# Down products of an expert layer in three f16 products, with the parts made by GpSimd

**Profile.** One profiled execution on the slowest core, in us unless ns is written; L12 is line 12 of the kernel. 1 busy time (PEld: TensorE's weight loads), 2 busy tenths in 40 slices (PEclk: granted clock), 3 DMA queues, 4 the chain that ended last, 5 costly groups with the idle time before them and its releaser, 6 DMA issues.

```text
span 204.9 us, 8075 instructions; the slowest of 8 cores (200.2 to 204.9 us)
## 1 busy us (share of the span) xinstructions
PE 186.6 (91%) x3439; PEld 133.5 (65%) x3439; DVE 146.3 (71%) x387; ACT 149.3 (73%) x253; POOL 99.3 (48%) x110
## 2 busy tenths in 40 slices
PE   8779987789979599998999999999999999999994
PEld 8646523325446367675776777666666689999994
DVE  0887579888899759897898988715132578777673
ACT  2378998998988949875768777688877856554661
POOL 8610776598999999999999800000000031400000
PEclk9999999999999969999999999999999999999999
DMA  5993869537023744644482663533420000000000
GB/s 145 251 312 146 133 200 146 68 102 205 5 67 90 203 136 96 167 81 166 132 200 82 158 155 96 119 106 113 120 84 6 0 5 0 5 0 16 2 3 13
DMA packets 15780, 21.17 MB, mean 103 GB/s; under 512 B 3328, under 2 KB 9856, under 8 KB 15360
## 3 DMA queue, kind: packets, MB, share of 16 engines
q1 hardware_dynamic: 15600, 20.45, 39.3%
q10 hardware_dynamic: 144, 0.21, 0.6%
HBM read 14.69 MB, written 4.39 MB: 93 GB/s over the span
## 4 chain that ended last, share of the span: by engine, by line
PE 57%; DVE 19%; ACT 13%; issue 7%; DMA 2%; ACTq 0%; DVEq 0%
PE psO L1477 12%; DVE mx L986 10%; PE psS L1391 8%; PE psM L1560 7%; PE psS L1431 6%; PE psS L1546 5%; PE psM L1338 3%; ACT xn L799 3%; PE psS L1322 3%; DMA xs<-x 2%; DVE mx L973 2%; ACT prob L703 2%; PE psO L1546 2%; PE psS L1362 1%; PE psM L1546 1%
## 5 line engine op out<-in xcount | busy, mean ns | idle before, releaser
L799 ACT ACTIVATE xn<-psS 128x1024 f32<-128x1024 f32 x64 | 65.2, 1023 | 21.9 <-PE psS L1391 21.3
L986 DVE TENSOR_REDUCE mx<-psM 128x1 f32<-128x512 f32 x90 | 57.5, 683 | 8.1 <-PE psM L1338 7.0
L1338 PE MATMUL psM<-kst,qb 64*128 64x512 f16 x112 | 41.6, 388 | 5.4 <-DVE mx L973 2.8
L1477 PE MATMUL psO<-xn,V 128*17 128x128 f32 x1024 | 41.4, 277 | 1.1 <-issue 0.9
L1431 PE MATMUL psS<-qb,kst 64*128 64x128 f16 x512 | 36.5, 218 | 0.0
L1391 PE MATMUL psS<-acur,pst 48*128 48x64 f16 x768 | 30.8, 192 | 2.9 <-issue 2.2
L1391 PEld LDWEIGHTS psS<-acur,pst 48*128 48x128 f16 x768 | 21.0, 95 | 13.2 <-issue 10.4
L1477 PEld LDWEIGHTS psO<-xn,V 128*17 128x17 f32 x1024 | 22.8, 97 | 9.3 <-issue 3.2
L188 POOL TENSOR_TENSOR newton<-rstd 128x1 f32<-128x1 f32 x6 | 1.2, 193 | 54.4 <-DVE rstd L169 54.1
L1431 PEld LDWEIGHTS psS<-qb,kst 64*128 64x128 f16 x512 | 24.2, 95 | 0.1
L852 ACT ACTIVATE G<-psS,b1s 128x128 f32<-128x128 f32 x43 | 15.5, 367 | 10.3 <-DVE hid L1178 5.1
(11 more groups left out here) (219 smaller groups left out, 322.7 us busy)
## 6 DMA issues: line engine op xcount, KB each, us to landing
pst<-p_parts SPq DMA_DIRECT2D x12, 256.0 KB, 3.7
p_parts<-pp SPq DMA_DIRECT2D x6, 512.0 KB, 5.5
w1raw<-w SPq DMA_DIRECT2D x5, 512.0 KB, 10.8
pst<-w SPq DMA_DIRECT2D x4, 512.0 KB, 4.2
kst<-pst SPq DMA_DIRECT2D x12, 128.0 KB, 4.5
pst<-p_parts SPq DMA_DIRECT2D x12, 128.0 KB, 3.3
xs<-x SPq DMA_DIRECT2D x4, 256.0 KB, 5.3
p_parts<-pp SPq DMA_DIRECT2D x4, 256.0 KB, 3.1
```

Source lines behind the costliest of these rows:

```text
L799: nc.scalar.activation(ET[:, k % 2, :], psS[:, k % 2, :], ACT.Exp).then_inc(s["exps"], 1)
L986: nc.vector.reduce_max(mx[:, job.m:job.m + 1], max_banks[job.bank], AX_X).then_inc(s["mxused"], 1)
L1338: nc.tensor.matmul(out, qb[side, n, gr].rearrange("p z i -> p (z i)"), kst[side, gr, cols(c)], start=True, stop=True).then_inc(s["mxs"], 1)
L1477: ins = nc.tensor.matmul(psO[32 * r:32 * r + VW, a * P:(a + 1) * P], V[:, j, at, :], ET[:, k % 2, at * P:(at + 1) * P], start=j == 0 and a ...
```

**Starting point.**

- median of 3 runs: 206.79 us (205.2 to 207.2)
- profiled execution, own time: 206.67 us
- its slowest core (core 4), first to last instruction: 204.9 us
- spans of the 8 cores: 200.2 to 204.9 us
- granted TensorE clock, mean of each core: 0.991 to 1.000
- busy: PE, PE weight loads, DVE, ACT, POOL: 91%, 65%, 73%, 71% and 48% of the span

**Task.**

```python
x = x + attention(layernorm(x))
x = x + ffn(layernorm(x))

def ffn(x):                       # x: 2048 x 128, E = 8 experts, F = 512
    ...                           # router: expert_mask holds the weights of the best two experts
    output = jnp.zeros_like(x)
    for e in range(E):
        x12 = jnp.einsum('bsd,df->bsf', x, W1[e]) + b1[e]
        x1, x2 = jnp.split(x12, 2, axis=-1)
        g = x1 * gelu_kernel(x2)
        y = jnp.einsum('bsf,fd->bsd', g, W2[e]) + b2[e]
        output = output + y * expert_mask[:, :, e][:, :, None]
    return output
```

**Patch.** W2 is loaded into the raw buffers of W1 in four pieces of two experts, scaled by 64 and split by GpSimd into f16 high and low parts in the place where f32 W2 stood. The hidden values stay f32 from VectorE, in four buffers of an expert each in the memory of `ex`; GpSimd makes their high and low f16 parts, two blocks at a time (the last expert's in pieces of 2, 1 and 1 blocks), into four buffers too. `down` is three f16 products (high x high, high x low, low x high). It follows its up product by eight blocks. The two inverse roots of tile 1 stand in GpSimd's program between the pieces of the hidden values, ahead of those that hold the blocks 6 and 18. W1 is scaled by 8. `hid` of before is left as a raw buffer of W1.

```diff
--- before.py
+++ after.py
@@ -68,7 +68,8 @@
 XS_RAW = OWN_RAWS
 LN_EPS, ROUTER_EPS = 1e-5, 1e-6
 GELU_CUBE, GELU_SCALE = 0.044715, 0.7978845608028654
-WSCALE = 64.0
+WSCALE, W2_SCALE = 8.0, 64.0
+HIDDEN_KEPT = 4
 
 BH = H + HPS
 FIRST = [("ident", P), ("wkC", D), ("bkC", 1), ("bqS", GROUPS), ("qmask", 1), ("zmask", GH), ("relI", 3), ("relJ", 3), ("gateT", 2 * H), ("relb", 3),
@@ -273,9 +274,14 @@
 
         w1p = prob[:, :, :, :, :].rearrange("p t c r k -> p (t c r k)").bitcast(F16).rearrange(
             "p (e a n) -> p e a n", e=E, a=2)
-        w2s = pst[:, 1].rearrange("p b k -> p (b k)").bitcast(F32).rearrange("p (e n d) -> p e n d", e=E, n=FT)
+        w2p = pst[:, 1].rearrange("p b k -> p (b k)").rearrange("p (e a m) -> p e a m", e=E, a=2)
+        in_ex = ex[:, :, :, :, :].rearrange("p t a e n -> p (t a e n)")
+        hidp = in_ex[:, 0:HIDDEN_KEPT * F].bitcast(F16).rearrange("p (u a m) -> p u a m", u=HIDDEN_KEPT, a=2)
+        hidf = in_ex[:, HIDDEN_KEPT * F:].rearrange("p (u m) -> p u m", u=HIDDEN_KEPT)
         xs_tail, xT_tail = xs[:, T - 2 * F // D:, :].rearrange("p t d -> p (t d)"), xT[:, S - 2 * F:]
         hid_raw = hid[:, :, :, :].rearrange("p a n k -> p (a n k)")
+        w2_raws = [w1raw[:, (i + 1) % OWN_RAWS, :] for i in range(4)]
+        W2_FREE = (2, 3, 4, E)
         raws = [*(w1raw[:, i, :] for i in range(OWN_RAWS)), xs_tail, xT_tail, hid_raw, w1raw[:, 0, :]]
 
         names = ["first", "later", "bn", "rs", "xn", "xn_act", "tr", "xt", "kc", "kh", "kl", "units", "w_small", "w_q",
...
@@ -341,6 +347,14 @@
             t, e = divmod(rest, E)
             return t, e, ft, rest
 
+        def hidden_whole(to, lo, hi):
+
+            return hidf[:, to % HIDDEN_KEPT, lo * P:hi * P]
+
+        def hidden_part(to, part, lo, hi):
+
+            return hidp[:, to % HIDDEN_KEPT, part, lo * P:hi * P]
+
         def place(t, c):
 
             return 2 * half_of(t, c)
@@ -456,8 +470,10 @@
                         sp.wait_ge(s["scores"], 2 * T)
                     else:
                         sp.wait_ge(s["w2_in"], 16 * i)
+                    sp.wait_ge(s["w_lo"], W2_FREE[i])
                     some = slice(i * E // W2_PIECES, (i + 1) * E // W2_PIECES)
-                    sp.dma_start(w2s[:, some], w2[some].rearrange("e (n p) d -> p e n d", p=P)).then_inc(s["w2_in"], 16)
+                    sp.dma_start(w2_raws[i].rearrange("p (e n d) -> p e n d", e=E // W2_PIECES, n=FT),
+                                 w2[some].rearrange("e (n p) d -> p e n d", p=P)).then_inc(s["w2_in"], 16)
 
                 first_highs(0, 0, 0)
                 lows_behind(0, 0, 0)
@@ -658,8 +674,40 @@
                 pool.wait_ge(s["lo"], place(1, 1) + 2)
                 for e in range(3, E):
                     split_w1(e)
-                for roots in ("rs1", "hrs1"):
-                    improve_root_beside(nc, pool, s[roots], g, QT - 1)
+
+                def split_w2(i):
+
+                    raw = w2_raws[i]
+                    pool.wait_ge(s["w2_in"], 16 * (i + 1))
+                    nc.gpsimd.tensor_scalar(raw, raw, W2_SCALE, 1.0, ALU.mult, ALU.mult).then_inc(s["w2_sc"], 1)
+                    if i == 0:
+                        pool.wait_ge(s["scores"], 2 * T)
+                    pool.wait_ge(s["w2_sc"], i + 1)
+                    raw = raw.rearrange("p (e m) -> p e m", e=E // W2_PIECES)
+                    some = slice(i * E // W2_PIECES, (i + 1) * E // W2_PIECES)
+                    nc.gpsimd.tensor_copy(w2p[:, some, 0, :], raw).then_inc(s["w2_hi"], 1)
+                    pool.wait_ge(s["w2_hi"], i + 1)
+                    nc.gpsimd.tensor_tensor(w2p[:, some, 1, :], raw, w2p[:, some, 0, :], ALU.subtract).then_inc(s["w2_lo"], 1)
+
+                for i in range(W2_PIECES):
+                    split_w2(i)
+
+                def hidden_parts(i, to, lo, hi):
+
+                    pool.wait_ge(s["hd"], FT * to + hi)
+                    if to >= HIDDEN_KEPT:
+                        pool.wait_ge(s["yps"], to - HIDDEN_KEPT + 1)
+                    nc.gpsimd.tensor_copy(hidden_part(to, 0, lo, hi), hidden_whole(to, lo, hi)).then_inc(s["hid_hi"], 1)
+                    pool.wait_ge(s["hid_hi"], i + 1)
+                    nc.gpsimd.tensor_tensor(hidden_part(to, 1, lo, hi), hidden_whole(to, lo, hi), hidden_part(to, 0, lo, hi),
+                                            ALU.subtract).then_inc(s["hid_lo"], 1)
+
+                pool.wait_ge(s["scores"], 3 * T + JC)
+                beside = {PIECE_OF[LAST_AT[at] // 2]: roots for at, roots in (("token_root", "rs1"), ("router_root", "hrs1"))}
+                for i, (to, lo, hi) in enumerate(HIDDEN_PIECES):
+                    if i in beside:
+                        improve_root_beside(nc, pool, s[beside[i]], g, QT - 1)
+                    hidden_parts(i, to, lo, hi)
 
             @block.scalar
             def _(act):
@@ -1157,7 +1205,7 @@
                     dve.wait_ge(done, 12)
                     nc.vector.tensor_tensor(wts[:, t, :], a, chosen[:, t, :], ALU.mult).then_inc(s[f"w{t}"], 1)
                     dve.wait_ge(s[f"w{t}"], 1)
-                    nc.vector.tensor_scalar(down_wts[:, t, :], wts[:, t, :], 1.0 / WSCALE, None, ALU.mult).then_inc(s["wd"], 1)
+                    nc.vector.tensor_scalar(down_wts[:, t, :], wts[:, t, :], 1.0 / (WSCALE * W2_SCALE), None, ALU.mult).then_inc(s["wd"], 1)
 
                 def copy_weights(t):
                     dve.wait_ge(s["wT_ps"], t + 1)
@@ -1173,9 +1221,9 @@
                     t, e, ft, to = hidden(n)
                     dve.wait_ge(s["x1ps"], n + 1)
                     dve.wait_ge(s["gl"], n + 1)
-                    if ft == 0 and to >= 2:
-                        dve.wait_ge(s["yps"], to - 1)
-                    nc.vector.scalar_tensor_tensor(hid[:, to % 2, ft, :], banks[X1_BANKS[n % PACE]][:, 0:P],
+                    if to >= HIDDEN_KEPT and ft % 2 == 0:
+                        dve.wait_ge(s["hid_lo"], PIECE_OF[2 * (to - HIDDEN_KEPT) + ft // 2] + 1)
+                    nc.vector.scalar_tensor_tensor(hidden_whole(to, ft, ft + 1), banks[X1_BANKS[n % PACE]][:, 0:P],
                                                    b1s[:, e, ft:ft + 1], G[:, n % PACE, :], ALU.add,
                                                    ALU.mult).then_inc(s["hd"], 1)
 
@@ -1259,7 +1307,7 @@
                 dve.wait_ge(s["av"], STEPS)
                 dve.wait_ge(s["o_ps"], UNITS - 1)
                 nc.vector.tensor_copy(osb[:, :], psO[:, 0:VH * P]).then_inc(s["osb"], 1)
-                dve.wait_ge(s["w_lo"], XS_RAW + 3)
+                dve.wait_ge(s["scores"], 3 * T + JC)
                 for n in range(HIDDEN):
                     t, e, ft, to = hidden(n)
                     gated_hidden(n)
@@ -1268,8 +1316,9 @@
                         normalize(UNITS - 1)
                     if n in beside:
                         beside[n](last)
-                    if ft == FT - 2 and to > 0:
-                        gather(to - 1)
+                    if n in GATHER_AFTER:
+                        gather(GATHER_AFTER[n])
+                gather(QT * E - 2)
                 gather(QT * E - 1)
 
             @block.tensor
@@ -1550,15 +1599,19 @@
                 def down(to, ft):
 
                     t, e = divmod(to, E)
-                    pe.wait_ge(s["hd"], FT * to + ft + 1)
+                    for i, (whose, lo, hi) in enumerate(HIDDEN_PIECES):
+                        if whose == to and lo == ft:
+                            pe.wait_ge(s["hid_lo"], i + 1)
                     if t == 0 and e % (E // W2_PIECES) == 0 and ft == 0:
-                        pe.wait_ge(s["w2_in"], 16 * (e * W2_PIECES // E + 1))
+                        pe.wait_ge(s["w2_lo"], e * W2_PIECES // E + 1)
                     if to == 0 and ft == 0:
                         pe.wait_ge(s["b2_in"], 1)
                     if to > 0 and ft == 0:
                         pe.wait_ge(s["acc"], to)
-                    ins = nc.tensor.matmul(banks[SUM_BANK][:, 0:P], hid[:, to % 2, ft, :], w2s[:, e, ft, :],
-                                           start=ft == 0, stop=ft == FT - 1)
+                    here = slice(ft * P, (ft + 1) * P)
+                    for k, (part, wpart) in enumerate(((0, 0), (0, 1), (1, 0))):
+                        ins = nc.tensor.matmul(banks[SUM_BANK][:, 0:P], hidp[:, to % HIDDEN_KEPT, part, here],
+                                               w2p[:, e, wpart, here], start=ft == 0 and k == 0, stop=ft == FT - 1 and k == 2)
                     if ft == FT - 1:
                         ins.then_inc(s["yps"], 1)
 
@@ -1677,13 +1730,14 @@
                 for n in range(2, HIDDEN):
                     t, e, ft, to = hidden(n)
                     up(n)
-                    if to > 0:
-                        for part in DOWN_AT[ft]:
-                            down(to - 1, part)
+                    for half in DOWN_AFTER.get(n, ()):
+                        for part in range(2):
```

(25 more changed lines are left out.)

**Forecast.** TensorE bounds the last stretch before the change, GpSimd's queue after it: the end moves from 202.8 to near 206.6 us (+3.8), plus half a microsecond beside a busy VectorE. Forecast 211.0 us, between 208.0 and 214.5.

**Effect.** Slower: a run takes 5.1% more time than it did.

The changed kernel took 215.73 us (215.21 to 216.34) against 206.16 us: 1.051 times the time before, 95% interval 1.046 to 1.056. That lies above the range of the prediction. The times in this document are medians of all runs, while the ratios and their intervals leave out slow executions, in which the cores of a die show a lower clock, so a ratio is not the quotient of the two times beside it. The profiled execution took 216.17 us; its slowest core (core 5) spans 214.4 us.

What follows compares the result with a forecast made beforehand.

Steps and rivals of the forecast that it cites:

- the expert stage passes from TensorE to GpSimd and grows by about 4 us: Last 64 blocks: GpSimd's hidden parts at 0.56 us a block against TensorE's 0.51, plus two roots; +3.8 us.
- The two roots: In GpSimd's queue among the hidden parts: 3.2 us each, the first hardly movable since VectorE releases it.
- the forecast's terms: GpSimd's queue behind the first root: 28 two-block pieces 31.4 us, two of one block 1.5, second root 3.2.
- the lag of eight blocks: Between up and down products in the last stretch: feeds GpSimd without gaps but gives no speed.
- From GpSimd's last part to the last gather: End of the kernel: GpSimd ends near 206, last down product and gather near 206.6 against 202.8 us.
- the splits of W2 fall where GpSimd has been idle: GpSimd's splitting of W2 falls in its idle time; no time was added for it.
- half a microsecond for GpSimd beside a busy VectorE: Allowance added to the +3.8 us for GpSimd working beside a busy VectorE.
- three f16 products take 0.08 us a block off TensorE, 5 us in all: Down products in the last 64 blocks: 0.17 us instead of 0.25 a block, 5 us off TensorE.
- The strongest way to the other side: A 256-column piece under 0.9 us leaves TensorE's 0.51 us a block bounding; near 202.5 us; faster by over 1%: 7%.

**Why the prediction was wrong.**

The time rose by 9.6 us (206.16 to 215.73). Its main cause is in two nearly equal parts, both GpSimd's new work: its passes over W2 blocked small VectorE operations of a routing chain ahead of the expert stage (about 4 us), and its queue of hidden parts lengthens the expert stage (3.6 us, and 2 more on cores where TensorE's clock fell).

- **Forecast: the expert stage passes from TensorE to GpSimd and grows by about 4 us. Right in the main.** The estimate was 0.40 + 0.67 us for a piece of two blocks and 1.12 us from piece to piece; the trace shows 0.40, 0.67 and 1.09. The two roots took 3.2 us each. From the first root to its last part GpSimd's queue took 38.9 us on a core that kept its clock, and the forecast's terms give 39.3. The stage went from 43.8 us to 47.4 on the cores that kept their clock. With one down product instead of three, the one core that kept its clock took 46.3 us; with one turn instead of three in the roots, 4.3 us less in GpSimd's queue, the stage took 44.1. So GpSimd's queue counted most; 7 us less of TensorE's work were worth 1.1 us. One thing the forecast put at nothing: the lag of eight blocks between an up product and its down product. Of the 3.6 us, 1.7 lie between the first and the last gated hidden block (40.7 to 42.4 us) and 1.9 behind the last one (3.1 to 5.0). There the lag leaves two experts' sums with a gather each, 1.37 us apart, where one was left; GpSimd's last parts, 1.5 us, end at nearly the same time. From GpSimd's last part to the last gather the forecast took 0.6 us (206 to 206.6); it was 1.5 (208.49 to 209.97). The end also took 5.0 us where these parts were ready 0.8 us ahead of the last products; no run changed the lag.
- **Forecast: the splits of W2 fall where GpSimd has been idle, and so cost nothing. Wrong, and this is the step that failed.** The sum put the splits at nothing and held only half a microsecond for GpSimd beside a busy VectorE. GpSimd was idle there, but VectorE was not: the routing of tile 0, a chain of some thirty operations of about 0.2 us, runs there. Beside a GpSimd pass many of them took 1 to 2.2 us and ended with the pass, and VectorE's busy time between the last shift copy and the copy of the outputs rose from 8.7 to 15.6 us. TensorE waits for VectorE at two places there. The division of the attention's outputs stands behind the blocked operations in VectorE's program: on seven cores TensorE stood 1.7 to 4.9 us for it, where it had stood 0.2. The chain itself ends in routing weights that TensorE must transpose before its last attention steps: on the slowest core it stood 3.3 us for them, and the granted clock was 0.66 in the 5 us behind. The stretch grew from 27.9 to 32.0 us. With the passes cut to one column it was 28.0 us and the time 211.94 us against 206.74; with the passes alone added to the old kernel it was 31.4 us and the time 210.86; with them moved ahead of the routing 27.8 us and 207.25.
- **The kinds that were blocked.** The additions, multiplications and scalings of the router over 8 to 64 columns read and write SBUF, and these were stretched. A reduction of the router (0.16 us) ran beside a cast unhindered, scalings of one column kept their 0.15 and 0.22 us and a reciprocal of 64 columns its 0.55 us beside GpSimd's passes, and so did the 64 gated hidden products, which read one operand from PSUM: 0.35 us each, before and after, with GpSimd busy nearly all the time. By the Trainium skill, SBUF — State Buffer, section "Who interferes with whom", VectorE and GpSimd share one pair of ports; an operation of VectorE in a two-port mode, or with two SBUF inputs beside a GpSimd instruction that reads SBUF, holds or awaits it for a whole instruction of the other, and a `tensor_reduce` or an operation with one SBUF input outside those modes does not. The trace agrees: the stretched operations of up to 64 columns end within 0.09 us of GpSimd's pass, and the kinds that the page lets through kept their durations.
- **Not forecast: TensorE's clock in the expert stage.** On four of the eight cores the stage took 49.4 to 49.7 us instead of 47.4. On each of these four the granted clock fell to 0.66 to 0.78 in 5 us between 180 and 190 us, on none of the others. On the slowest it was 0.68 from 185 to 190 us, where a core with a stage of 47.5 us shows 1.00, behind a stretch with GpSimd in the second root and TensorE busy 2.9 of 5 us. That the clock is the 2 us is read from the traces alone, since no run changed it by itself (with one turn in each root it held on seven cores, which took 44.1 to 44.2 us; the eighth came into the stage behind a wait of 4.0 us, showed 0.79 from 166 to 170 us and took 45.2); why it fell on half of the cores, with the same 2.9 us of work ahead of it, stays open:

```profile
180.00:185.00 5.00, 2.90 (x49) 2.59 (x47) 3.45 (x11) 1.92 (x7) 4.02 (x15) 0.98 0.01 3
185.00:190.00 5.00, 4.38 (x44) 3.92 (x42) 2.73 (x8) 2.20 (x7) 4.60 (x11) 0.68 0.00 0
```

```profile
180.00:185.00 5.00, 2.91 (x48) 2.51 (x46) 3.23 (x11) 2.22 (x7) 4.10 (x15) 1.00 0.02 3
185.00:190.00 5.00, 4.63 (x75) 4.25 (x72) 4.33 (x18) 2.80 (x9) 4.60 (x10) 1.00 0.00 0
```

  (Windows of the changed kernel, core 5 above and core 3 below; the PE column is first, PEclk stands behind POOL.)

- **Forecast: three f16 products take 0.08 us a block off TensorE, 5 us in all. Right by the product, wrong by the stage.** They took 0.17 us where they follow each other. But with GpSimd's two loads lightened (W2's passes on one column, the low hidden part by a cast) the stage was 45.3 us, still over the 43.8 of before: 0.4 us shorter up to the last hidden block and 1.9 longer behind it. TensorE's expert (four blocks) took 2.26 us at best, against 2.34. The first down products of each expert lost about 0.25 us to the wait for the sum bank and the restart, so only 0.02 us a block was left of the 0.08. The strongest way to the other side, a time near 202.5 us if GpSimd's piece were quick enough, was thus not there either: with a piece of 0.81 us and no passes over W2 the kernel took 207.86 us.

The start of the stage moved by 6.0 us on the median core, of which the routing stretch explains 4.1. Another 1.2 us lies ahead of it, in the attention steps, where the start also differs by some 5 us between cores of one execution; the rest is that medians of parts don't add up. What those 1.2 us are stays open.

**What to carry to other kernels.**

Before work is put on an idle GpSimd, look at what VectorE does in the same stretch: here a chain of many 0.2 us operations on SBUF lost up to a whole GpSimd instruction (2.1 us) at a link, while reductions and operations with one operand in PSUM passed. Long GpSimd passes may stand beside those: moved beside VectorE's maxima, the same passes left the routing stretch at its old 28 us. And a saving in products counts only if the engine that prepares their operands keeps up with the products, with everything that stands in its queue. Here its parts took 0.55 us a block, less than the 0.585 of TensorE in the kernel before (2.34 us for four), but two roots of 3.2 us stood in the same queue, and behind the last block came 1.5 us of parts and, by the lag, two sums. The waits at the accumulation bank must stay covered in the new order too: TensorE's block was 0.565 us (2.26 for four) where its products alone take 0.50.

**What was not expected of the hardware.**

An operation of VectorE over 64 columns of f32, 0.20 us by itself, took 2.17 us beside one GpSimd subtraction of 2.14 us; the share of the two engines' busy time says nothing of this, since the blocked time is counted as VectorE's busy time (8.7 to 15.6 us for the same operations). And 3.3 us without work for TensorE were followed by 5 us at a granted clock of 0.66, so that a wait was paid for again behind it.
